# TensorE's order per graph: first column scores ahead of the transposes, masked values next to the plain values

**Profiler page.** The page is one execution under the profiler, slowest core; times in us unless marked ns, Lnnn a source line. Parts: engine busy times, 40 slices in busy tenths (PEclk is TensorE's granted clock), DMA queues, the critical chain, the costliest instruction groups (busy, mean ns, idle before and its releaser), DMA issues.

```text
span 440.6 us, 9729 instructions; the slowest of 8 cores (436.8 to 440.6 us)
## 1 busy us (share of the span) xinstructions
PE 409.7 (93%) x3766; PEld 356.2 (81%) x3766; DVE 363.6 (83%) x901; ACT 263.1 (60%) x555; POOL 212.6 (48%) x235
## 2 busy tenths in 40 slices
PE   7898889999999999999999999999999999989980
PEld 7766788689878987898888977898788868978960
DVE  5788385788799988998899988997999779966782
ACT  3241625398548954795479755976399436864620
POOL 2134666726483539255844576265825292430020
PEclk9999999999999999999999999999999999999597
DMA  7538620616061714262244515260606042000001
GB/s 154 170 101 263 144 80 3 169 45 171 3 143 26 191 53 100 70 145 95 66 104 96 147 23 145 59 162 22 169 19 174 26 94 74 2 25 1 1 26 32
DMA packets 29272, 39.60 MB, mean 90 GB/s; under 512 B 3816, under 2 KB 17952, under 8 KB 29088
## 3 DMA queue, kind: packets, MB, share of 16 engines
q1 hardware_dynamic: 29216, 38.88, 34.0%
HBM read 14.69 MB, written 2.10 MB: 38 GB/s over the span
## 4 chain that ended last, share of the span: by engine, by line
PE 60%; DVE 21%; ACT 5%; POOL 4%; DMA 4%; issue 2%; SPq 2%; POOLq 0%; DVEq 0%; ACTq 0%
PE pair L1269 32%; PE pair L1296 12%; PE pair L1320 4%; DVE leaky_s L954 4%; PE pair L1284 3%; PE pair L1422 3%; PE pair L1376 3%; DVE stats L886 2%; DVE qk L970 2%; DVE pair L945 2%; PE pair L1310 2%; POOL rstd L475 2%; SPq L343 2%; DMA stack_r<-qk 2%; DVE x L901 1%
## 5 line engine op out<-in xcount | busy, mean ns | idle before, releaser
L633 ACT ACTIVATE leaky_s<-leaky_s,low_r 128x256 f32<-128x256 f32 x124 | 61.5, 497 | 13.2 <-DVE low_r L954 11.8
L479 POOL TENSOR_TENSOR act_r_lo<-act,act_r_hi 128x512 fp32r<-128x512 f32 x32 | 44.0, 1376 | 42.5 <-DVE act_r_hi L1180 28.8
L473 POOL TENSOR_TENSOR rstd<-mv,eps 128x2 f32<-128x2 f32 x32 | 7.3, 229 | 94.6 <-DVE mv L890 94.6
L626 ACT ACTIVATE leaky_s<-pair 128x1024 f32<-128x1024 f32 x28 | 28.8, 1028 | 38.2 <-PE pair L1310 34.5
L329 POOL TENSOR_TENSOR probs<-probs,rel 128x512 f32<-128x512 f32 x28 | 33.1, 1204 | 16.5 <-DVE rel L1089 14.6
L621 ACT ACTIVATE probs<-pair 128x1024 f32<-128x1024 f32 (+1 forms) x30 | 30.1, 1010 | 18.2 <-PE pair L1320 17.8
L964 DVE TENSOR_REDUCE mx_a<-pair 128x4 f32<-128x1024 f32 x32 | 38.2, 1219 | 3.0 <-PE pair L1396 1.8
L954 DVE CUSTOM_DVE_ANT_0 leaky_s<-pair,off_q 128x256 f32<-128x256 f32 x112 | 40.5, 417 | 0.0
L945 DVE TENSOR_TENSOR pair<-pair,leaky_s 128x1024 f32<-128x1024 f32 x28 | 34.4, 1228 | 5.2 <-ACT leaky_s L626 5.1
L1320 PE MATMUL pair<-ident,leaky_s 128*128 128x128 f32 x248 | 33.4, 282 | 1.8 <-ACT v_a L621 1.5
L673 ACT ACTIVATE probs<-pair 128x1024 f32<-128x1024 f32 x32 | 31.8, 1024 | 3.4 <-PE pair L1412 3.2
(11 more groups left out here) (232 smaller groups left out, 1210.0 us busy)
## 6 DMA issues: line engine op xcount, KB each, us to landing
stack_a<-qk SPq DMA_DIRECT2D x84, 128.0 KB, 2.4
stack_r<-qk SPq DMA_DIRECT2D x84, 128.0 KB, 2.4
xt<-in_xT SPq DMA_DIRECT2D x8, 256.0 KB, 2.9
adj_a<-in_adjT SPq DMA_DIRECT2D x8, 256.0 KB, 3.1
xn<-in_x SPq DMA_DIRECT2D x8, 256.0 KB, 2.9
adj_q<-in_adj SPq DMA_DIRECT2D x8, 256.0 KB, 3.4
out<-n SPq DMA_DIRECT2D x7, 256.0 KB, 2.1
leaky_s<-in_w SPq DMA_DIRECT2D x3, 512.0 KB, 6.0
```

The costliest lines, as they stand in the source:

```text
L479: return nc.gpsimd.tensor_tensor(dst, src, hi, ALU.subtract)
L633: last = nc.scalar.activation(rows[:, k, t], rows[:, k, t], ACT.Exp, scale=-1.0, bias=low_r[:, p, k, t:t + 1], accum_out=den_r[:, t, k * G ...
```

**Timings so far.**

| what | before |
|---|---|
| time, median of 3 runs | 443.33 us (lowest 442.58) |
| the profiled execution's own time | 442.43 us |
| its span, slowest core | 440.6 us (cores 436.8 to 440.6) |
| TensorE matmuls busy | 409.7 us, 93% |
| VectorE, ScalarE, GpSimd busy | 83%, 60%, 48% |
| mean granted TensorE clock, cores | 0.978 to 0.991 |
| chain that ended last | TensorE 60%, VectorE 21%, ScalarE 5%, DMA 4% |
| TensorE's waits for the DMA of stack_r | 1.3 us in all, 2 times, longest 0.9 |
| TensorE's waits for x2t_lo | 1.2 us in all, 2 times, longest 0.6 |
| DMA stack_r, issue to landing, median | 2.4 us |

**Reference program.**

```python
# layer 0
scores = einsum('bhid,bhjd->bhij', q, k) / sqrt(dh)
attn = softmax(scores)
for r in range(4):
    out += einsum('bhij,bhjd->bhid', attn * (adj == r), x @ Wv[r] + bv[r])
x = ln(x + out @ Wo + bo)
x = ln(x + gelu(x @ W1 + b1) @ W2 + b2)
# layer 1
e = einsum('whqd,whkd->whqk', q, k)
e = where(e >= 0, e, 0.2 * e)
attn = softmax(where(adj > 0, e, -9e15))
h = einsum('whqk,whkd->whqd', attn, v)
out = ln(concat([ln(h), x]) @ Wffn.T)
return ln(out) + x
```

**Patch.** In every turn in which both g1 and g3 are there, the first column scores of g3 (score_cols(0)) move ahead of the transposes of x2 and of the attention result. In every turn with g2 and g3, one(0), the masked values of heads 0 to 3, moves up to stand right behind both(1), the plain values; second_rows(0) then comes before the value projection lv of layer 1, and ScalarE waits for lv's semaphore itself before it copies the result. No instruction of TensorE is added or removed.

```diff
@@ ScalarE
                     copy(n1t_hi[:], bank(B_N1T)).then_inc(n1t_hi_done.sem, 1)
                 if g1 is not None:
+                    act_e.wait_ge(rv_mm.sem, rv_mm.at(g1))
                     copy(v_r[:], bank(B_LV)).then_inc(rv_done.sem, 1)
@@ TensorE
                     pe.wait_ge(probs_r.sem, probs_r.at(g1))
                     row_values(B_RV).then_inc(pvr_mm.sem, 1)
+                if g1 is not None and g3 is not None:
+                    pe.wait_ge(ashifted.sem, ashifted.at(g3))
+                    pe.wait_ge(stacked_a[0].sem, stacked_a[0].at(g3))
+                    pe.wait_ge(stacked_a[1].sem, stacked_a[1].at(g3))
+                    score_cols(0, B_AC[0]).then_inc(sta_mm.sem, 1)
                 if g2 is not None:
                     if opened(g2):
                         idle(B_X, 16)
@@
-                elif g3 is not None:
+                elif g3 is not None and g1 is None:
                     pe.wait_ge(ashifted.sem, ashifted.at(g3))
                     pe.wait_ge(stacked_a[0].sem, stacked_a[0].at(g3))
                     pe.wait_ge(stacked_a[1].sem, stacked_a[1].at(g3))
@@
                 if closing(g2):
                     return closing_start(g2)
-                if g2 is not None:
-                    pe.wait_ge(rqk_split.sem, rqk_split.at(g2))
-                    row_products(B_LV, (x2t_hi, x2t_lo), "lv").then_inc(rv_mm.sem, 1)
-                    pe.wait_ge(stacked_r[0].sem, stacked_r[0].at(g2))
-                    second_rows(0, B_RR[0]).then_inc(sr_mm.sem, 1)
                 if g3 is not None:
                     if opened(g3):
                         idle(B_FIRST_V[0], 3)
                     pe.wait_ge(v_biased.sem, v_biased.at(g3))
                     pe.wait_ge(probs1_done[0].sem, probs1_done[0].at(g3))
                     one(0).then_inc(pv1_mm.sem, 1)
+                if g2 is not None:
+                    pe.wait_ge(stacked_r[0].sem, stacked_r[0].at(g2))
+                    second_rows(0, B_RR[0]).then_inc(sr_mm.sem, 1)
+                    pe.wait_ge(rqk_split.sem, rqk_split.at(g2))
+                    row_products(B_LV, (x2t_hi, x2t_lo), "lv").then_inc(rv_mm.sem, 1)
```

**Outcome.** The kernel now needs 0.72% more time.

The changed kernel takes 446.69 us (median of 5 runs, 445.65 to 448.98) beside 443.64 us for the kernel before; the ratio is 1.0072, 95% interval 1.0046 to 1.0098. It is slower by about 3 us.

What follows compares the result with a forecast made beforehand. TensorE, busy 93% of the span, was taken to set the pace. The sum 443.3 + 2 + 2 - 0.7 gave about 446.5 us, lowered to 446.0 for stall caught up by slack; range 442.0 to 449.5.

Steps and rivals of the forecast that it cites:

- First move: Column scores ahead of x2's transposes: copy, subtraction and q projection come some 0.45 us later, about 2 us lost over six turns.
- the give-back of 0.1 us per turn: At the transposes of x2 and the attention result: joining the two sets may give back 0.1 us.
- The early scores buy nothing: At ScalarE after the moved column scores: it copies x2t_hi before their exponentials, so no gain.
- Second move: Row scores ahead of lv, masked values joined: waits for late stacks lose some 2 us over seven turns, near 0.7 returned.
- The give-back: At the plain and masked values standing together: about 0.1 us back each, near 0.7 us in all.
- The last term: Over the whole kernel: slack given to other engines may catch up some stall, so 446.0 instead of about 446.5 us.
- The strongest way to a slower end: At the row scores: late landing as the rule, 1 us waiting in each of seven turns, near 454 us; chance 0.07.

Runs made afterwards that it cites:

- the second profile of the change: The whole change, unedited, run again on another chip beside the column-score move alone, against the kernel before: 446.55 us, ratio 1.0063.
- half of the first move: Against the kernel before, only two of the four matmuls of column scores 0 go ahead of x2's transposes, masked values unmoved: 445.77 us, ratio 1.0050.

**Why the prediction was right in its sum, and where its terms were off.**

The main cause: the four matmuls of column scores that now stand ahead of the transposes of x2 (the output of layer 0) delay the q projection of layer 1, which is made from these transposes, and TensorE waits 0.51 us for it with nothing else in its order that could go first. That costs 0.53 us a turn on every core (4.46 instead of 3.93 us from the row values to the q projection), 3.16 us in the six turns, of a loss of 3.46 us between the first and the last turn. With the first move alone the kernel took 446.0 us beside 443.8, and 445.0 beside 443.9 on another chip; with the second move alone 443.3 beside 443.8.

The prediction, 446.0 us with a range of 442.0 to 449.5, held the measured 446.69, and its direction was right. Two of its terms were off, in opposite directions, and its last one was not seen.

- First move, the column scores ahead of the transposes, forecast at about 2 us lost. The mechanism was right: transposes, ScalarE's copy, VectorE's subtraction and the projection follow one another without slack, and each comes later by what stands ahead. With two of the four matmuls ahead the stretch was 4.22 us, with all four 4.46. The size was off: 3.16 us. The step that failed is the give-back of 0.1 us per turn for the two sets of transposes standing together, set against a delay of 0.45. The delay was 0.57 us at the transposes, of which 0.53 arrived at the projection. With two matmuls ahead and the transposes not joined, 0.29 of 0.34 us arrived: joining gave nothing back. What it saves TensorE it saves just ahead of a wait of 0.5 us.
- The early scores buy nothing: right. In the turn at 209 us ScalarE took their exponentials at 212.76 us, right behind its copy of the transposed x2 at 212.26. The scores had ended by 211.79, and before that copy ScalarE stood idle for 0.48 us. The Trainium skill, "TensorE: Matmul & The Clock Gate", section "Architectural detail: the array is 16× 32×32, not 1× 128×128", says that ScalarE and VectorE work through their queues strictly in order; the trace agrees for ScalarE, with those 0.48 us.
- Second move, the masked values next to the plain ones and the row scores ahead of the value projection, forecast at 2 us of waits for stack_r (the stacked q and k of layer 1, brought by DMA) less 0.7 us given back, so 1.3 us lost. These waits grew from 1.7 to 3.3 us in the mean of the cores, so 1.6 us, near the forecast. The give-back was mis-sized: the stretch from the column sums to the second masked values (heads 4 to 7) grew only by 0.21 us in seven turns (50.07 to 50.28), so at least 1.4 us, 0.2 us a turn, came back from values that stand together; it was about 1.6 us in the second profile of the change (stretch 49.77, waits 3.1 us). Alone the move cost nothing between the first and the last turn (279.11 beside 279.06 us), and the time was 0.5 us lower by the medians (443.3 beside 443.8) and 1.1 us by the ratio (0.9975, 0.9953 to 0.9997). On top of the first move it cost 0.4 to 1.1 us in that stretch and 1.5 us by the medians of runs whose ratios overlap in their intervals; which of these is its true worth is not settled.
- The last term, 0.5 us taken off because slack might catch up some of the stall, was not seen: from the first to the last turn the kernel grew by 3.46 us, no less than the two stretches together (3.37).
- The errors, 1.2 us too little in the first move and 1.1 us too much in the second, nearly cancelled. That the sum came out so close is luck.
- The strongest way to a slower end, stacks late by 1 us in each of seven turns, did not happen: the waits for stack_r came to 2.7 to 3.9 us on a core over all turns, and the longest one on a core was 0.9 to 1.6 us, once 1.8.

One thing is left without a full explanation: with the first move alone the waits for stack_r were 1.0 us in the mean of the cores, on two chips, instead of 1.7, which pays back 0.7 of its 3.2 us. Nearly half of that is one turn of the profile of before, in which two cores waited 1.4 and 1.2 us; with half of the first move five cores had such a wait in the same turn, and the mean was 2.2 us. So these waits scatter from one profile to the next; whether the first move lowers them is not shown.

The order of row scores and value projection matters by itself. With the joined values but the value projection left ahead of the row scores, the waits for the stacks fell back to 1.0 to 2.7 us on a core, and the kernel still was no faster (444.3 us): the row scores then came late for ScalarE and VectorE, and TensorE lost 3.1 us in seven turns waiting for the low part of n1t, the transposed norm that its last product of a turn reads.

**What to carry to other kernels.**

Where an engine is busy 93% of the time, ask of each product that is moved which chain of other engines hangs on the product that it overtakes: if that chain ends in a wait of the same engine, the moved work is paid for nearly in full, here with 0.53 of 0.57 us a turn. Bringing a product forward gave nothing here, because its reader could not take it; look at what stands ahead of the reader on its own engine. And a saving just ahead of a wait, as that of the joined transposes was, is worth nothing.

**What the runs showed of the hardware.**

One wait in the steady turns cost nearly twice its length. On the slowest core of the first profile of the changed kernel TensorE waited 1.83 us for the stacks, and behind that wait its granted clock fell to half. Timeline of TensorE, 262 to 286 us:

```profile
270.81 0.74 PE L1311 MATMUL pair<-stack_r 96*128 96x256 f32 x4 [1.83 <-DMA stack_r<-qk]
271.39 0.57 PE L1270 MATMUL pair<-lv_hi,x2t_hi 128*128 128x256 f32 x2
...
273.89 1.05 PE L1285 MATMUL pair<-ident,n 128*128 128x128 f32 x4
...
275.37 1.07 PE L1297 MATMUL pair<-leaky_s,v_a 128*32 128x256 f32 x16
```

The granted clock of that core by windows (us; busy time of PE, PEld, DVE, ACT, POOL; then clock, DMA share, GB/s):

```profile
268.00:270.00 2.00, 0.98 (x20) 0.32 (x12) 2.00 (x1) 0.00 (x0) 2.00 (x3) 1.00 0.19 44
270.00:272.00 2.00, 1.19 (x8) 1.20 (x9) 0.97 (x1) 0.41 (x1) 2.00 (x2) 0.86 0.90 207
272.00:274.00 2.00, 2.00 (x11) 2.00 (x11) 1.23 (x1) 0.61 (x1) 1.44 (x3) 0.50 0.87 201
274.00:276.00 2.00, 2.00 (x21) 1.66 (x23) 0.39 (x1) 1.02 (x2) 0.00 (x0) 0.78 0.86 260
276.00:278.00 2.00, 2.00 (x23) 1.63 (x14) 1.76 (x7) 1.10 (x2) 0.26 (x1) 1.00 0.34 88
```

The value projection took 2.50 us (271.39 to 273.89) instead of 1.42 (222.92 to 224.34, a turn earlier), and what follows up to the second masked values 1.48 us instead of 1.01, so 1.55 us on top of the wait of 1.83. A clock of 0.50 is the lower of the two levels, 1.2 against 2.4 GHz. The Trainium skill, "TensorE: Matmul & The Clock Gate", section "What's actually happening", names these two; the trace agrees, with 0.50 and 1.00. On no other core, and in none of the other seven profiles, did the clock fall between 60 and 390 us, also not behind waits of up to 1.8 us, so this is one event on one core, and what set it off is not shown. It is part of why that core's span (447.2 us) stands out among the eight, beside the wait itself, and is no part of the 3.16 us.
